# Last layer of a two-layer decoder: the four engines' orders of work within a turn rearranged

**Profile.** The page is one execution under the profiler, slowest core; times in us unless marked ns, Lnnn a source line. Parts: engine busy times, 40 slices in busy tenths (PEclk is TensorE's granted clock), DMA queues, the critical chain, the costliest instruction groups (busy, mean ns, idle before and its releaser), DMA issues. The chain is left out here.

```text
span 1359.0 us, 21042 instructions
## 1 busy us (share of the span) xinstructions
PE 1072.8 (79%) x6769; PEld 893.7 (66%) x6770; DVE 936.5 (69%) x1865; ACT 592.4 (44%) x1626; POOL 363.3 (27%) x493
## 2 busy tenths in 40 slices
PE   1599999675787599999425688888888888887887
PEld 1378888552376388889213577776777768776787
DVE  5689999766773012222399998989899898989321
ACT  0244444140361323323002466757665655757553
POOL 1001011100033200000500344626363443636232
PEclk9789999885895699999666799999999999999899
DMA  8015710000006656665270000000000000000000
GB/s 285 16 70 183 248 35 5 1 0 0 1 1 249 254 206 224 240 246 197 66 312 0 1 1 1 8 0 8 0 0 8 0 8 0 8 0 8 1 9 9
DMA packets 23974, 98.88 MB, mean 73 GB/s; under 512 B 3728, under 2 KB 15184, under 8 KB 17584
## 3 DMA queue, kind: packets, MB, share of 16 engines
q1 hardware_dynamic: 16080, 73.60, 14.7%
q10 hardware_dynamic: 5200, 17.37, 3.9%
q0 software_dynamic: 2640, 7.21, 1.5%
HBM read 87.96 MB, written 21.76 MB: 81 GB/s over the span
## 5 line engine op out<-in xcount | busy, mean ns | idle before, releaser
L2008 PE MATMUL bank<-n_hA_hi_reduced,ffn_h 128*128 128x256 f32 x512 | 125.1, 288 | 9.5 <-POOL n_hA_lo_reduced L1831 5.9
L2008 PE MATMUL bank<-n_hB_hi_reduced,ffn_h 128*128 128x256 f32 x512 | 128.7, 294 | 1.5 <-DVE n_hB_lo_reduced L2345 1.5
L2008 PE MATMUL bank<-n_hB_lo_reduced,ffn_h 128*128 128x256 f32 x512 | 124.2, 286 | 0.0
L2008 PE MATMUL bank<-n_hA_lo_reduced,ffn_h 128*128 128x256 f32 x512 | 122.3, 282 | 0.0
L1625 ACT ACTIVATE e_hT<-bank,e_b 128x128 f32<-128x128 f32 x184 | 52.6, 368 | 129.9 <-PE bank L1568 129.9
L2008 PEld LDWEIGHTS bank<-n_hA_hi_reduced,ffn_h 128*128 128x128 f32 x512 | 98.6, 193 | 11.2 <-POOL n_hA_lo_reduced L1831 10.5
L2008 PEld LDWEIGHTS bank<-n_hB_hi_reduced,ffn_h 128*128 128x128 f32 x512 | 100.7, 197 | 3.3 <-issue 3.3
L2259 DVE TENSOR_TENSOR d_prod<-d_qk,d_xT 128x512 f32<-128x512 f32 x128 | 102.1, 837 | 0.5
L2008 PEld LDWEIGHTS bank<-n_hB_lo_reduced,ffn_h 128*128 128x128 f32 x512 | 100.6, 197 | 1.7 <-issue 1.7
L2008 PEld LDWEIGHTS bank<-n_hA_lo_reduced,ffn_h 128*128 128x128 f32 x512 | 98.5, 192 | 0.1
L1650 DVE TENSOR_TENSOR e_y<-bank,e_b 128x256 f32<-128x256 f32 x23 | 9.8, 425 | 125.6 <-PE bank L1580 125.6
(11 more groups left out here) (347 smaller groups left out, 2690.9 us busy)
## 6 DMA issues: line engine op xcount, KB each, us to landing
e_w<-in_W SPq DMA_DIRECT2D x23, 1024.0 KB, 6.1
ffn_weights<-in_F ACTq DMA_DIRECT2D x2, 5632.0 KB, 21.0
e_piece<-ffn_weights SPq DMA_DIRECT2D x11, 1024.0 KB, 4.8
ffn_h<-ffn_weights SPq DMA_DIRECT2D x2, 4096.0 KB, 18.8
ffn_w<-ffn_weights SPq DMA_DIRECT2D x3, 1024.0 KB, 8.3
expert_rows<-zero ACTq DMA_DIRECT2D x1, 2944.0 KB, 10.6
e_xs<-expert_rows SPq DMA_DIRECT2D x23, 128.0 KB, 4.7
expert_out<-e_y POOLq DMA_DIRECT2D x23, 128.0 KB, 2.0
```

Source lines behind the costliest of these rows:

```text
L2008: last = nc.tensor.matmul(F[f % 2][:, 0:PAIR], weight(w[:, k, f * P:(f + 1) * P], fast), operand(src[part][1][:, k, :], fast), start=(c == ...
```

**Timings so far.**

| what | value |
|---|---|
| median of 3 runs | 1357.84 us (1355.26 to 1358.79) |
| profiled execution: its own time, its span | 1360.66 us, 1359.0 us |
| busy over the span: PE, PEld, DVE, ACT, POOL | 1072.8, 893.7, 936.5, 592.4, 363.3 us |
| busy in 1000 to 1075 us: PE, PEld, DVE, ACT, POOL | 66.06, 56.75, 67.63, 45.88, 34.64 us |
| granted TensorE clock, whole span; 1000 to 1075 us | 0.908; 0.98 |

**Task.**

```python
x = _layernorm(x + _L0_ffn_ref(x, ...), axis=-1)
x = _layernorm(x + _L1_attn_ref(x, W_Q, W_K, W_V), axis=-1)
x = _layernorm(x + _L1_xattn_ref(x, ctx_768, ..., mask), axis=-1)
x = _layernorm(x + _L1_ffn_ref(x, ...), axis=-1)

# L1_attn: per token, over its own 16 heads of 16
Q, K, V = (input @ W.T for W in (W_Q, W_K, W_V))
tran_V = jnp.einsum('bldh,blhe->blde', softmax(K over heads), V)
out = jnp.einsum('blhd,blde->blhe', softmax(Q), tran_V)

# L1_xattn: layernorm of x, 16 heads of 64 against 64 context rows, masked softmax, @ Wo + bo

# L1_ffn
h = silu(tlin(x, w1)) * tlin(x, w2)
h = gelu(tlin(h, h1))
h = gelu(tlin(h, h2))
return tlin(h, w3)
```

**Patch.** The steps themselves stay the same; their places in the four lists change. In VectorE's list the end of a trip moves to the head of the next one, so its loop runs one trip less, with one more trip written out in front and one more behind.

```diff
--- before.py
+++ after.py
@@ -1851,32 +1851,32 @@
 
                 if not (isinstance(n, int) and n < 2):
                     tile(x_powered, n, 0)
-                tile(attn_powered, n - 1, 0)
-                if isinstance(n, int) and n == 1:
-                    x_powered(2, 1, 0)
-                pair(gated_product, n - 2, 0, 2)
+                pair(gated_product, n - 2, 0, 4)
                 pair(gate_lower, n - 2, 0, 1)
-                pair(gated_product, n - 2, 2, 4)
+                pair(gated_product, n - 2, 4, 6)
                 pair(gate_lower, n - 2, 1, 2)
-                pair(gated_product, n - 2, 4, 5)
+                pair(gated_product, n - 2, 6, 7)
                 pair(gate_lower, n - 2, 2, 3)
-                pair(gated_product, n - 2, 5, 8)
+                pair(gated_product, n - 2, 7, 8)
                 pair(gate_lower, n - 2, 3, 8)
-                row_of(added, n - 3, 1)
                 row_of(y_powered, n - 3, 0)
-                pair(lower_parts, n - 2, 0, 0, 2)
                 row_of(y_powered, n - 3, 1)
-                pair(lower_parts, n - 2, 0, 2, 5)
-                tile(attn_powered, n - 1, 1)
                 if not (isinstance(n, int) and n == 0):
                     tile(x_powered, n, 1)
-                pair(lower_parts, n - 2, 0, 5, 8)
+                pair(lower_parts, n - 2, 0, 0, 3)
+                tile(attn_powered, n - 1, 1)
+                pair(lower_parts, n - 2, 0, 3, 8)
                 tile(out_powered, n - 1, 0)
+                pair(lower_parts, n - 2, 1, 0, 2)
                 tile(x5_kept, n - 1, 0)
-                pair(lower_parts, n - 2, 1, 0, 8)
+                pair(lower_parts, n - 2, 1, 2, 8)
                 tile(out_powered, n - 1, 1)
+                row_of(added, n - 2, 0)
+                tile(attn_powered, n, 0)
+                if isinstance(n, int) and n == 0:
+                    x_powered(2, 1, 0)
+                row_of(added, n - 2, 1)
                 tile(x5_kept, n - 1, 1)
-                row_of(added, n - 2, 0)
 
             for u in range(2):
                 g.wait_ge(m.y_stored[u], 16 * ((NS + 1 - u) // 2))
@@ -2026,25 +2026,27 @@
                 tile(qkv, n, 0)
                 pair(hidden, n - 2, 0, 0, 2, fast)
                 tile(turned_probs, n - 1, 0)
-                pair(hidden, n - 2, 0, 2, 7, fast)
+                pair(hidden, n - 2, 0, 2, 6, fast)
                 tile(summed, n - 1, 0)
+                pair(hidden, n - 2, 0, 6, 7, fast)
                 tile(turned_xn, n - 1, 1)
                 pair(hidden, n - 2, 0, 7, 8, fast)
+                tile(scores, n - 1, 1)
+                pair(hidden, n - 2, 1, 0, 2, fast)
                 tile(turned_x3, n, 1)
-                tile(scores, n - 1, 1)
-                pair(hidden, n - 2, 1, 0, 3, fast)
+                pair(hidden, n - 2, 1, 2, 3, fast)
+                tile(qkv, n, 1)
                 tile(turned_x5, n - 1, 0)
                 pair(hidden, n - 2, 1, 3, 5, fast)
-                tile(qkv, n, 1)
                 tile(turned_probs, n - 1, 1)
                 pair(hidden, n - 2, 1, 5, 8, fast)
                 tile(summed, n - 1, 1)
                 row_of(final, n - 2, 0, fast)
+                tile(turned_x5, n - 1, 1)
                 row_of(final, n - 2, 1, fast)
-                tile(turned_x5, n - 1, 1)
-                pair(first, n - 1, 0, 4, fast)
+                pair(first, n - 1, 0, 2, fast)
                 tile(turned_xn, n, 0)
-                pair(first, n - 1, 4, 8, fast)
+                pair(first, n - 1, 2, 8, fast)
                 tile(scores, n, 0)
 
             def turns(fast):
@@ -2149,33 +2151,34 @@
                 tile(x3_copied, n, 0)
                 pair(gate_upper, n - 2, 7, 8)
                 tile(score_exp, n - 1, 0)
-                pair(hidden, n - 2, 0, 0, 5)
+                pair(hidden, n - 2, 0, 0, 3)
+                tile(v_copied, n, 0)
+                pair(hidden, n - 2, 0, 3, 4)
                 tile(probs_copied, n - 1, 0)
-                pair(hidden, n - 2, 0, 5, 7)
+                pair(hidden, n - 2, 0, 4, 6)
                 tile(qk_exp, n, 0)
                 tile(xn_copied, n - 1, 1)
-                pair(hidden, n - 2, 0, 7, 8)
-                tile(v_copied, n, 0)
-                pair(hidden, n - 2, 1, 0, 1)
+                pair(hidden, n - 2, 0, 6, 8)
+                pair(hidden, n - 2, 1, 0, 2)
                 tile(x3_copied, n, 1)
-                pair(hidden, n - 2, 1, 1, 3)
+                pair(hidden, n - 2, 1, 2, 3)
                 tile(score_exp, n - 1, 1)
                 pair(hidden, n - 2, 1, 3, 4)
+                tile(v_copied, n, 1)
+                pair(hidden, n - 2, 1, 4, 5)
                 tile(x5_copied, n - 1, 0)
-                tile(v_copied, n, 1)
-                pair(hidden, n - 2, 1, 4, 6)
                 tile(probs_copied, n - 1, 1)
-                pair(hidden, n - 2, 1, 6, 8)
+                pair(hidden, n - 2, 1, 5, 8)
                 tile(x5_copied, n - 1, 1)
                 tile(qk_exp, n, 1)
-                pair(first, n - 1, 0, 2)
+                pair(first, n - 1, 0, 4)
                 pair(gate_upper, n - 1, 0, 1)
-                pair(first, n - 1, 2, 4)
-                pair(gate_upper, n - 1, 1, 2)
                 pair(first, n - 1, 4, 6)
                 tile(xn_copied, n, 0)
+                pair(gate_upper, n - 1, 1, 2)
+                pair(first, n - 1, 6, 7)
                 pair(gate_upper, n - 1, 2, 4)
-                pair(first, n - 1, 6, 8)
+                pair(first, n - 1, 7, 8)
                 pair(gate_upper, n - 1, 4, 7)
 
             for n in range(2):
@@ -2358,65 +2361,65 @@
 
                 if not (isinstance(n, int) and n == 1):
                     tile(x3_moments, n, 0)
+                row_of(y_normed, n - 4, 1)
+                tile(attended, n - 2, 1, 1)
+                tile(attended, n - 2, 1, 2)
+                tile(attended, n - 2, 1, 3)
+                tile(attention_summed, n - 2, 1)
+                tile(prepared, n - 1, 0)
+                tile(x4_and_xn, n - 2, 1)
+                tile(out_summed, n - 2, 0)
                 tile(x3_normed, n - 1, 1)
-                tile(out_summed, n - 2, 0)
                 tile(softmaxes, n - 1, 0)
                 tile(contexts, n - 1, 0, 0)
+                tile(contexts, n - 1, 0, 1)
+                tile(scores_max, n - 2, 1)
+                tile(contexts, n - 1, 0, 2)
                 tile(x5_normed, n - 2, 0)
-                tile(scores_max, n - 2, 1)
-                tile(contexts, n - 1, 0, 1)
-                tile(contexts, n - 1, 0, 2)
                 tile(contexts, n - 1, 0, 3)
+                tile(attended, n - 1, 0, 0)
                 tile(probabilities, n - 2, 1)
-                tile(attended, n - 1, 0, 0)
                 tile(attended, n - 1, 0, 1)
-                tile(x5_split, n - 2, 0)
+                tile(prepared, n - 1, 1)
                 tile(attended, n - 1, 0, 2)
                 tile(attended, n - 1, 0, 3)
                 tile(out_summed, n - 2, 1)
-                tile(prepared, n - 1, 1)
+                tile(x5_split, n - 2, 0)
                 tile(x5_normed, n - 2, 1)
                 if isinstance(n, int) and n == LAST + 3:
                     last_lower_parts(0)
                     last_lower_parts(1)
                 row_of(sums_read, n - 3, 0)
+                tile(attention_summed, n - 1, 0)
+                tile(x5_split, n - 2, 1)
                 row_of(sums_read, n - 3, 1)
-                tile(x5_split, n - 2, 1)
                 if isinstance(n, int) and n == LAST + 2:
                     last_gates()
-                tile(attention_summed, n - 1, 0)
-                row_of(y_moments, n - 3, 0)
                 tile(softmaxes, n - 1, 1)
                 tile(x4_and_xn, n - 1, 0)
                 if isinstance(n, int) and n == 1:
                     x3_moments(2, 1, 0)
                 tile(contexts, n - 1, 1, 0)
                 tile(contexts, n - 1, 1, 1)
+                tile(x3_normed, n, 0)
                 tile(contexts, n - 1, 1, 2)
-                tile(x3_normed, n, 0)
+                row_of(y_moments, n - 3, 0)
                 tile(scores_max, n - 1, 0)
+                tile(x3_moments, n, 1)
                 tile(contexts, n - 1, 1, 3)
                 tile(attended, n - 1, 1, 0)
                 tile(probabilities, n - 1, 0)
                 row_of(y_moments, n - 3, 1)
                 row_of(y_normed, n - 3, 0)
-                tile(attended, n - 1, 1, 1)
-                row_of(y_normed, n - 3, 1)
-                tile(attended, n - 1, 1, 2)
-                tile(x3_moments, n, 1)
-                tile(attended, n - 1, 1, 3)
-                tile(attention_summed, n - 1, 1)
-                tile(prepared, n, 0)
-                tile(x4_and_xn, n - 1, 1)
 
             v.sem_inc(y_read, 2)
-            for n in range(3):
+            for n in range(4):
                 trip(n)
```

(8 more changed lines are left out.)

**Forecast.** No engine alone was taken to bound the last layer; the rest is waiting handed between the four lists. Of some 6 us a turn, 1.5 us times 8 turns gives 12 us: 1358 - 12 = 1346 us, range 1329 to 1361.

**Effect.** The edit saved 0.69% of the run time.

The kernel takes 1348.39 us (median of 6, 1344.85 to 1351.46) against 1356.8 us for the kernel before (median of 6). The ratio is 0.9931 with a 95% interval of 0.9914 to 0.9949, so the change is worth 8.4 us by the medians and 9.4 us by the ratio. The profiled execution took 1345.33 us, its span is 1343.7 us. That span is 15.3 us shorter than the one before, and 6.0 us of this lie ahead of the last layer, in code that the change doesn't touch: the first tile's x3 is normalised at 659.74 us against 665.69 us. The rest is in the turns. From the first tile's first probabilities to the last ones (16 of them) it is 557.4 us, against 566.9 us before, 9.5 us less.

A forecast was written before the change was run, and what follows sets the result against it.

The forecast's parts named there:

- 1.5 us in each of eight turns: Last layer: of some 6 us a turn that the moves touch, 1.5 us shortens the turn, times 8 turns: 12 us.
- The exponents start no sooner: ScalarE takes them behind the same three gelus, so part of VectorE's gain returns as waiting for the cross attention's sum.
- The quarter of products put ahead of the probabilities: VectorE, second tile: about 2.5 us of products and sums fill the place where it stood idle for 2.96 us.
- The gate reads: ScalarE no longer stops for GpSimd's product every two units: most of 2.2 us a turn back, about 1 us bought.
- The way to the other side: A step moved late (second tile's x3, output's sum) costs TensorE 1 us a turn net: about 1366 us; slower 0.19.

**Why the prediction was right in size and wrong in its main term.**

**The total.** Forecast were 1346 us and a gain of 12 us; measured were 1348.39 us against 1356.8 us, 8.4 us by the medians, a ratio of 0.9931 (0.9914 to 0.9949). From the first to the last probabilities the traces show 566.9 and 557.4 us. The direction and the size held, but the terms of the sum did not carry them: instead of 1.5 us in each of eight turns it was 2.3 us in each of four steady turns (77.35 and 75.09 us), 0.4 us in all the others together, and it came from a step that the sum doesn't have. That the sum came out near the measurement was luck. All figures "in four turns" below are read over four whole steady turns of one trace.

**The main cause: TensorE no longer waits for ScalarE's copy of v.** The prediction did not count it. Before the change ScalarE's list copies the first tile's v behind the whole first hidden matrix, and so behind the exponents of the same tile's queries and keys (which wait for VectorE), the copy of xn and two table loads. TensorE may not transpose the second tile's x3 before that copy. The kernel before, timeline of ScalarE, and the transposes on TensorE at its end:

```profile
1032.21 1.28 ACT L2090 ACT_TABLE_LOAD   x1
1034.44 0.63 ACT L2090 ACTIVATE d_qk<-d_qk 128x512 f32<-128x512 f32 x1 [0.94 <-DVE d_qk L2233]
1035.75 0.81 ACT L2095 ACTIVATE d_xT<-bank,gb 128x128 f32<-128x128 f32 x2 [0.68 <-PE bank L1928]
1036.57 1.28 ACT L2142 ACT_TABLE_LOAD   x1
...
1038.60 0.38 ACT L2085 ACTIVATE d_xT<-bank 128x256 f32<-128x256 f32 x1
...
1039.13 0.41 PE L1910 MATMUL bank<-ident,d_x 128*128 128x128 f32 x2 [1.58 <-ACT d_xT L2085]
```

The first tile's qkv matmuls start at 1012.71 us and end at 1015.56 us, the copy (L2085) comes at 1038.60 us, and TensorE stood for it for 1.58 us. With this copy moved five hidden units ahead and the second tile's x3 transposes put behind the scores and two hidden units, and nothing else changed in the kernel before, the kernel took 1344.07 us, a ratio of 0.9907 (0.9875 to 0.9939), and the steady turn went from 77.35 to 74.87 us. With the old feed of these transposes put back into the changed kernel the turn went from 75.09 to 78.65 us and the ratio to 1.008 (1.0053 to 1.0107); TensorE waited 9.3 us in four turns for the copy and none for the first tile's x3, which had been moved back as well. The copy and the place of the transposes were only moved together; how they share the gain is open. By the rows above the copy ends at 1038.98 us, and the scores behind the transposes run until 1043.43 us, so the transposes put later might have passed the old copy without a wait. No run tests this.

**How a wait of 1.6 us reached the exponents.** It lay ahead of the second tile's scores and of the second hidden matrix. Three gelus of that matrix stand ahead of the second tile's exponents in ScalarE's list, so TensorE's wait delayed them too. The first of these gelus in the kernel before, then with the copy moved:

```profile
1045.36 0.47 ACT L2142 ACTIVATE n_hA_hi_reduced<-bank,sc 128x256 fp32r<-128x256 f32 x1 [6.38 <-PE bank L2008]
```

```profile
1031.63 0.47 ACT L2143 ACTIVATE n_hA_hi_reduced<-bank,sc 128x256 fp32r<-128x256 f32 x1 [4.63 <-PE bank L2008]
```

Counted from the table load ahead of the first tile's exponents (1012.98 and 1001.29 us) the gelu came after 32.38 us and after 30.34 us, 2.04 us earlier. The wait of 1.58 us and the 0.41 us of the transposes make up nearly all of that. With the copy moved, VectorE's wait for the exponents fell from 12.3 to 5.0 us in four turns without any move in VectorE's list. "The exponents start no sooner", because they stay behind the same three gelus, was therefore the step that failed: the place in the list stayed, but what the gelus waited for did not. The exponents of the second tile came 37.0 us behind the first tile's before and 35.2 us with the copy moved (by their table loads, at 1012.98 and 1049.98 us, and at 1001.29 and 1036.49 us).

The turn fell by 2.5 us, and this path gives 1.7 us of it: from the first tile's probabilities to the second's it is 36.9 us before and 35.2 us with the copy moved (mean of four turns). The other 0.8 us lie between the second tile's probabilities and the next turn's, 40.5 and 39.7 us. There TensorE's clock fell in three of four turns before and in one of four with the copy moved, behind waits of nearly the same length (2.1 to 2.3 us). Without a fall this stretch takes 39.4 us in both kernels, with one 40.8 us and more. Whether the copy makes these falls rarer or the one profiled execution had fewer of them is open.

**The quarter of products put ahead of the probabilities.** Right as a mechanism, too big as a term. VectorE's wait for the exponents went from 12.3 to 1.0 us in four turns. With this one move undone the wait was 8.4 us again, and the turn grew by 0.38 us, from 75.09 to 75.47 us, at a median of 1349.97 us against 1348.39 us, which is no clear difference: VectorE's idle time is partly handed on as a wait for the sum of the cross attention (2.5 us with the move undone, 5.6 us with it).

**The gate reads.** About 1 us a turn was counted on for them. TensorE's wait for them fell from 6.2 us in four turns to almost nothing, but not by the mechanism that the prediction names, that ScalarE no longer stops for GpSimd's product after every two units. With the old order of the reads and products put back into the changed kernel the wait stayed away (the longest was 0.2 us), the turn was 75.33 us and the time 1347.99 us. And with the early copy of v alone the wait stayed at 6.2 us and the time was 1344.07 us. The kernel before shows what it waited for: TensorE's third unit starts at 1078.12 us after 1.54 us of waiting, and ScalarE's first gate reads stood behind the exponents of the second tile's queries and keys with their two table loads, from 1073.99 to 1077.21 us. TensorE's new list puts the transposes of the second tile's x5, which these steps of ScalarE stand behind, ahead of one of the two last products instead of behind both. That is the likely reason why the wait went; no run changed it alone.

**The way to the other side.** The prediction feared that a step which comes late in one list holds TensorE back. This happened, at other steps than it named (the sum of the cross attention, for which VectorE waited 17.6 us in four turns where its new list ran alone, and the probabilities). The later transposes of the second tile's x3 held nothing back; they are part of the gain above. TensorE's wait for the probabilities grew from 14.9 to 20.5 us in four turns, and the longest from 2.3 to 2.9 us. Behind some of these waits its clock falls to half, as it does in the kernel before: three times in its four turns, and five times in those of the changed kernel. In the changed kernel, timeline of TensorE (start us, duration us):

```profile
1011.53 1.42 PE L1947 MATMUL bank<-ident,d_pr 128*128 128x128 f32 x8 [2.63 <-DVE d_pr L2306]
...
1012.97 0.41 PE L2008 MATMUL bank<-n_hA_lo_reduced,ffn_h 128*128 128x256 f32 x1
...
1015.90 0.28 PE L2008 MATMUL bank<-n_hA_hi_reduced,ffn_h 128*128 128x256 f32 x1
```

After 2.63 us of waiting a matmul shows 0.41 us, and 0.28 us from about 1015.9 us on. TensorE is busy 1.6 us longer in the four turns than in the kernel before, and 3.4 us longer than with the copy alone moved, where the clock fell once (270.3, 268.8 and 266.9 us).

**The rest of the new order wins nothing by itself.** VectorE's new list in the kernel before gives a ratio of 1.007 (1.0048 to 1.0093), a turn of 79.03 us; the new lists of the other three engines without it give 0.9991 (0.9967 to 1.0015), 76.31 us; all four give 75.09 us, and the early copy with the later transposes gives 74.87 us. Most of the large rearrangement only repairs, on one engine, what it moved on another.

**What bounds the turn now** is VectorE in part: with one quarter of the second tile's products left out of each turn, 3.2 us of its work, the turn fell by 1.34 us, and 2.0 us a turn came back as a wait for TensorE's scores.

**What to carry to other kernels.**

Where four engines walk fixed lists, look first for a short step that stands far behind the moment it is ready, behind steps that wait for something else; here a copy of 0.38 us stood 23 us behind the matmuls whose result it reads, and moving it, and the transposes that wait for it, gave as much as the whole new order. An idle time that the profile shows is not its price: 1.9 us a turn of waiting on VectorE cost 0.38 us a turn or nothing, a wait of TensorE of 1.5 us a turn for the gate reads stayed in the kernel with the early copy, which took 1344.07 us, and another of 1.6 us a turn was worth 1.7 us, as it lay ahead of work that others wait for. When a wait goes away, undo the move that was meant to remove it: here the wait for the gate reads stayed away without its move. Change one place at a time and measure it before a whole order is rebuilt.

**What the runs showed of the hardware.**

TensorE's clock fell from its upper level (2.4 GHz, 1.00) to the lower one (1.2 GHz, 0.50) after it had stood for 3.31 us (VectorE's new list alone), for 2.63 us (all changed) and for 2.31 us (the old x3 feed put back), and was back 6.3, 4.4 and 3.0 us after it went on. The length of the wait alone does not decide it: in the kernel before it fell after two waits of 2.25 us and one of 2.13 us and stayed up after another of 2.13 us, and in the changed kernel it stayed up after 2.53 and 2.60 us. After waits of 1.59 us for the probabilities it stayed up. The Trainium skill, "TensorE: Matmul & The Clock Gate", Part 1, says that the gate passes half of the pulses when the engine was not busy of late; the traces agree. So a wait of TensorE can cost more than its length.

VectorE's busy time is not fixed by its work. Over four turns with the same instructions it was 279.3 us in the kernel before, 279.9 us in the changed one and 265.9 us with VectorE's list of before in it. Most of the difference lies in the products (128x512, fp32), 103.5 us in the changed kernel and 91.2 us with the old list in it. In the kernel before the 50 of the four turns that ran without a 128x256 operation of GpSimd beside them took 0.68 us each (0.675 to 0.694); the 78 that overlapped one took 0.91 us in the mean and up to 1.25 us; in the changed kernel it is 0.68 us for 56 and 0.98 us for 72. So a move in any list that shifts GpSimd against VectorE also changes how long VectorE is busy.

ScalarE's change from gelu to exponents took 1.3 us in all: the last gelu ends at 1049.97 us, the table load runs for 1.28 us from 1049.98 us, and the first exponent starts at 1051.28 us. The Trainium skill, "ScalarE: Activation LUTs", section "What ACT_TABLE_LOAD costs", has 1283 ns for the load, which agrees, and a further drain of 1380 ns for each switch, which this trace doesn't show; the measurement decides.
